# Loading and converting the second half's first weights during the first stage, with a reordered first half, front and slot, on one core

## The chip, the cores and the metric

One core of a Trainium2 chip runs the whole program. The metric is the time of one execution on the device, in microseconds; the time before is 2331.81 us, the median of three runs (2328.58 to 2332.75). Engines are called TensorE (PE in the rows; PEld is its weight load), VectorE (DVE), ScalarE (ACT), GpSimd (POOL) and SyncE (SP, which issues the DMAs). TensorE's clock has two levels here, 1.2 and 2.4 GHz; the rows give the granted clock as a share of the upper one.

## What is computed

x has 4 batches of 512 tokens with 128 channels, all float32. The first half is an attention with 16 heads of 8 channels and 4 predicted future keys a token, followed by an MLP; the second is 6 layers of a windowed attention (16 heads of 64, window 32) and a gated MLP.

```python
# first half
h = layernorm(x) ; q, k, v, f = split(h @ W_qkvf.T, 4)
s = q k' / sqrt(8), causal ; s_future = q . (conv(f) @ Wk')     # 4 more columns
p = softmax([s, s_future]) ; x1 = x + (p_causal v + p_future v_future) @ W_proj.T
x1 = x1 + gelu(layernorm(x1) @ W_ff1) @ W_ff2 ; x = layernorm(x + x1)
# second half, 6 layers
q, k, v = split(shift_tokens(x) @ Wqkv[l], 3)
q, k = rotary(l2norm(q) * qs), rotary(l2norm(k) * ks)           # with a position scale
a = softmax(8 * q k' over own and previous window, masked) v
x = x + a @ Wo[l]
a, gate = split(layernorm(shift_tokens(x)) @ W1[l] + b1, 2) ; x = x + (a * gelu(gate)) @ W2[l] + b2
out = layernorm(x_before + x)
```

## The kernel before

The order of every engine's work is written out by hand, with one list of instructions for each engine and counting semaphores between them (class `Signal`). A block (`nc.Block()`) ends with all engines waiting for one another. Activations lie with channels on the partitions and 512 tokens of a batch on the free axis.

`first_half` (from line 86) has five blocks. The first loads x and eleven constants on SP's queue (L212), then SP raises every signal to its first value; VectorE waits for all twelve loads and makes two bf16 copies (L221, L222). The second transposes x on TensorE (L231) and copies it with ScalarE (L238). The third, a loop of two rounds with two batches each, makes the layer norm (means by matmul L248, L252), the projections (L257, L260), the future keys and values (L269 to L290) and the largest future scores (L345 to L353). The fourth goes through the heads: a batch has 8 pairs of heads, a pair 3 units (query tiles 0 and 1, tile 2, tile 3, with 384, 384 and 512 columns a head). For a unit TensorE makes scores with a mask matmul (L391, L395), VectorE the largest value and the bias from it (L475, L479), ScalarE the exponentials (L455), TensorE the transposes (`turn`, L405), VectorE a copy (`keep_T`, L488) and TensorE the values (L419); TensorE's order is scores of unit u, turn of u-1, values of u-2. A masked query (`qm`, L377), two products per pair, and a masked value (`vm`, L371) come from GpSimd, which runs them in a loop over batches. The fifth block, a loop of two rounds, makes the future part, the output projection, the MLP and the norms (L520 to L647).

`second_half` (from L650) first has a block that loads four tables and stores x (L771, L772) and sets buffers to zero. Then one block holds all 24 rounds (6 layers of 4 batches) as front, 23 slots and a last round. A round makes 16 chunks of q and k (`project`, L950: each three float32r matmuls, the weights split in a high and a low part). ScalarE keeps each chunk and its square (L1238, L1241), SP swaps halves of channels by DMA (L827), GpSimd multiplies the swapped part by sine (`times_sin`, L885), VectorE the chunk by cosine (`times_cos`, L1398), and GpSimd adds the two (`rotated`, L892). `head_sums` (L956) sums four chunks' squares; from them come the norms (L1404 to L1412, L997) that scale the chunks (L1419). Two projections share two PSUM banks, so project i waits for the cosine product of chunk i-2. Value weights (`value_weights`, L972, kept by L1246) and 16 value windows (`weighted_values`, L984, kept by L1260) make the values. Attention goes by four groups g: mask matmuls and scores (L1009, L1017), `maxima` and `differences` (L1424, L1432), exponential (L1264), `totals` (row sums and their reciprocal, L1441, L1446), `divide` on GpSimd (L898), `turn` (L1034), a copy (L1270) and `values` (L1050). Then come the layer norm and MLP (L1062 to L1093).

The front runs round 0 to its scaled chunks: it loads the layer's weights, splits them on GpSimd (`tables`, L864, L866; the rotary tables times the gains, L872) and goes through the 16 chunks. A slot r interleaves attention and MLP of round r with the chunks of round r+1. A block of its own ends the program (final norm, transposes, store, L1556 to L1599).

Of the kernel before, what the change touches and what calls it, by code (L numbers as in the profile page):

```python
# [7 lines left out]
F32 = mybir.dt.float32  # L8
# [60 lines left out]
def build(nc, d, out, x1):  # L69
    with ExitStack() as ctx:  # L70
# [15 lines left out]
        first_half(nc, d, xT, ident, ident16, mean_w, eps_col, consts_in, consts_ok)  # L86
        second_half(nc, d, out, x1, xT, ident, ident16, mean_w, eps_col, out_stored)


def first_half(nc, d, xT, ident, ident16, mean_w, eps_col, consts_in, consts_ok):  # L90


    with ExitStack() as ctx:
# [38 lines left out]
        rT, num = z, newx  # L132

        qm = sb("a_qm", [P, 2, 2, T])
        vm = sb("a_vm", [P, 4, NT, P])
# [5 lines left out]
        probs = sb("a_probs", [P, 2, 2, T])  # L141
        pT = sb("a_pT", [P, 2, 2, T])
# [35 lines left out]
        pool_qm, pool_vm = sig("a_pool_qm", APAIRS), sig("a_pool_vm", 4)  # L178
        pe_s, dve_rmax, dve_nmax, act_exp = sig("a_pe_s", NU), sig("a_dve_rmax", NU), sig("a_dve_nmax", NU), sig("a_act_exp", NU)
# [10 lines left out]
        pool_seen = ctx.enter_context(nc.semaphore("a_pool_seen"))  # L190
        signals = [s for s in list(locals().values()) if isinstance(s, Signal)]

        def of(i, n, size):

            return bass.ds(i * (2 * size) + n * size, size)

        def part(b, size):

            return slice(b * size, (b + 1) * size) if isinstance(b, int) else bass.ds(b * size, size)
# [5 lines left out]
        with nc.Block() as block:  # L205
            @block.sync
            def _(sp):
                for dst, src in ((xtok, "x"), (ident[:], "ident"), (mean_w[:], "mean_w"), (cmask32[:], "a_cmask"),
                                 (headcol[:], "a_headcol"), (rowmask[:], "a_rowmask"), (lnv[:], "a_lnv"),
                                 (wT[:], "a_wT"), (bd[:], "a_bd"), (wproj[:], "a_wproj"), (wff1[:], "a_wff1"),  # L210
                                 (wff2[:], "a_wff2")):
                    sp.dma_start(dst, d[src]).then_inc(consts_in, 16)  # L212
                for s in signals:
                    sp.sem_inc(s.handle, s.per)
                sp.wait_ge(consts_in, 16 * 12)

            @block.vector
            def _(dve):
                nc.vector.memset(eps_col[:], LN_EPS).then_inc(consts_ok, 1)
                dve.wait_ge(consts_in, 16 * 12)  # L220
                nc.vector.tensor_copy(ident16[:], ident[:]).then_inc(consts_ok, 1)  # L221
                nc.vector.tensor_copy(cmask[:], cmask32[:]).then_inc(consts_ok, 1)  # L222

        with nc.Block() as block:
            @block.tensor
            def _(pe):

                pe.wait_ge(consts_in, 16 * 12)
                for n in range(NB):
# [4 lines left out]
            @block.scalar  # L234
            def _(act):
                for n in range(NB):
                    act.wait_ge(tr_done.handle, tr_done.at(0, n + 1))
                    nc.scalar.activation(xT[:, n * T:(n + 1) * T], bank[:, 0, n, :], ACT.Copy).then_inc(tr_kept.handle, 1)  # L238


        with nc.Block() as block:
            @block.tensor
            def _(pe):
                pe.wait_ge(tr_kept.handle, tr_kept.at(0, NB))
                with pe.Fori(0, NB // 2) as i:
                    for n in range(2):
                        pe.wait_ge(dve_fl.handle, dve_fl.at(i, n - 1))
                        nc.tensor.matmul(bank[:, n, 0, :], mean_w[:], xT[:, of(i, n, T)], start=True, stop=True)\  # L248
                            .then_inc(pe_mean.handle, 1)
                    for n in range(2):  # L250
                        pe.wait_ge(act_sq.handle, act_sq.at(i, n + 1))
                        nc.tensor.matmul(bank[:, n, 1, :], mean_w[:], sq[:, n, :], start=True, stop=True)\  # L252
                            .then_inc(pe_var.handle, 1)
                    for n in range(2):
# [29 lines left out]

                    for n in range(2):
# [10 lines left out]
            def _(act):  # L296
                with act.Fori(0, NB // 2) as i:
                    table()
                    for n in range(2):
                        act.wait_ge(dve_xc.handle, dve_xc.at(i, n + 1))  # L300
                        nc.scalar.activation(sq[:, n, :], xc[:, n, :], ACT.Square).then_inc(act_sq.handle, 1)
                    for n in range(2):
# [19 lines left out]
            def _(dve):  # L322
                with dve.Fori(0, NB // 2) as i:
# [19 lines left out]
                    for n in range(2):  # L343
# [9 lines left out]
                        nc.vector.tensor_scalar(most, most, -1.0, None, ALU.mult).then_inc(dve_nfl.handle, 1)  # L353

# [7 lines left out]
        with nc.Block() as block:  # L362
            @block.gpsimd
            def _(pool):
                with pool.Fori(0, NB) as b:
                    for p in range(APAIRS):
                        if p % 2 == 0:
                            i = p // 2
                            pool.wait_ge(pe_pv.handle, pe_pv.at(b, UP * (p + 2) - NU))
                            pool.sem_inc(pool_seen, 1)  # L370
# [1325 lines left out]
```

## Time and profile before

| | us |
|---|---|
| median of three runs | 2331.81 |
| the profiled execution, its own time | 2324.56 |
| its span, first to last instruction | 2322.7 |

| engine | busy us | share of the span |
|---|---|---|
| TensorE, matmul | 2017.6 | 87% |
| VectorE | 1361.5 | 59% |
| ScalarE | 1378.1 | 59% |
| GpSimd | 1277.5 | 55% |

The mean granted clock is 0.968 of the upper level. Busy time is an average over stages of different kinds, so it is read by stage; a busy TensorE needn't be TensorE at its peak, as its matmuls overlap.

### The profile page before, as it was taken

How to read it: one execution, taken by the hardware profiler on the slowest of the kernel's cores; microseconds unless marked ns; L12 is line 12 of the kernel's file. 1: busy time of each engine (PE TensorE's matmuls, PEld its weight loads, DVE VectorE, ACT ScalarE, POOL GpSimd, SP SyncE). 2: the span in 40 equal slices, each digit the busy share in tenths (PEclk: the TensorE clock that was granted, in tenths of full speed). 3: DMA queues.
4: the chain of work that ended last, by engine and by line, in shares of the span. 5: the costliest groups of instructions: out<-in, count | busy, mean ns of one | idle time of the engine just before them, and what ended most of it. 6: DMA issues, size and time to landing. Idle time of an engine off the chain costs nothing. (4 is left out here: it accounts for less than half of the span.)

```text
span 2322.7 us, 67575 instructions
## 1 busy us (share of the span) xinstructions
PE 2017.6 (87%) x28560; PEld 1107.5 (48%) x28656; DVE 1361.5 (59%) x1922; ACT 1378.1 (59%) x2392; POOL 1277.5 (55%) x628
## 2 busy tenths in 40 slices
PE   7888888675799999989999998999999998999986
PEld 5555555332344454444554445544445544445442
DVE  1277777642556656565566555565655665566652
ACT  3344444334566666667666667666667666676643
POOL 0122222206566875668755687666777658676540
PEclk9899999886899999999999999999999999999998
DMA  1000000005222333223332232322323323233201
GB/s 46 0 2 1 1 1 1 1 0 164 50 54 74 83 93 74 51 71 96 71 84 50 72 92 65 84 65 65 92 56 84 93 54 86 53 78 75 64 12 37
DMA packets 48632, 133.41 MB, mean 57 GB/s; under 512 B 15268, under 2 KB 18640, under 8 KB 46416
## 3 DMA queue, kind: packets, MB, share of 16 engines
q1 hardware_dynamic: 48336, 129.15, 22.5%
q8 instruction: 224, 3.67, 0.7%
q14 instruction: 72, 0.59, 0.1%
HBM read 26.34 MB, written 2.10 MB: 12 GB/s over the span
## 5 line engine op out<-in xcount | busy, mean ns | idle before, releaser
L885 POOL TENSOR_TENSOR part<-part,rot 128x1024 f32<-128x1024 f32 x192 | 456.5, 2378 | 366.1 <-DMA part<-raw 366.1
L892 POOL TENSOR_TENSOR qk<-part,qk 128x1024 f32<-128x1024 f32 x192 | 457.0, 2380 | 9.6
L984 PE MATMUL ps_b<-wvo,xs 128*32 128x512 f32 x3072 | 383.9, 602 | 13.3 <-ACT vw L1260 9.2
L1398 DVE TENSOR_TENSOR qk<-ps_a,rot 128x512 f32<-128x512 f32 x384 | 262.9, 690 | 192.7 <-ACT raw L1238 132.6
L1238 ACT ACTIVATE raw<-ps_a 128x512 f32<-128x512 f32 x384 | 226.0, 589 | 209.6 <-PE ps_a L950 206.2
L1260 ACT ACTIVATE vw<-ps_b 128x512 f32<-128x512 f32 x384 | 223.8, 595 | 170.2 <-PE ps_b L984 169.7
L898 POOL TENSOR_TENSOR prob<-prob,sinv 128x1024 f32<-128x1024 f32 x96 | 183.9, 1915 | 180.4 <-DVE sinv L1446 180.1
L1241 ACT ACTIVATE sqr<-raw 128x512 f32<-128x512 f32 x384 | 242.3, 631 | 36.7 <-ACT raw L1238 1.5
L455 ACT ACTIVATE a_probs<-a_bank,a_nmax 128x128 f32<-128x128 f32 (+3 forms) x256 | 132.2, 525 | 176.2 <-DVE a_nmax L479 176.1
L1050 PE MATMUL ps_o<-vw,probT 128*32 128x128 f32 x5952 | 195.4, 279 | 32.0 <-ACT probT L1270 28.9
L950 PE MATMUL ps_a<-xs_hi,wqk_hi 128*128 128x512 f32 x384 | 176.4, 459 | 35.5 <-POOL wqk_lo L866 22.4
L1050 PEld LDWEIGHTS ps_o<-vw,probT 128*32 128x32 f32 x5952 | 166.4, 112 | 83.9 <-ACT probT L1270 63.5
L377 POOL TENSOR_TENSOR a_qm<-a_qT,a_headcol 128x512 f32<-128x512 f32 x64 | 65.1, 1039 | 218.0 <-PE a_bank L395 218.0
L984 PEld LDWEIGHTS ps_b<-wvo,xs 128*32 128x32 f32 x3072 | 81.1, 109 | 208.5 <-ACT vw L1260 107.4
L1017 PEld LDWEIGHTS ps_a<-qk 64*32 64x32 f32 x12288 | 133.4, 105 | 49.8 <-issue 49.7
L1017 PE MATMUL ps_a<-qk 64*32 64x64 f32 x12288 | 150.5, 225 | 7.4 <-issue 7.4
L950 PE MATMUL ps_a<-xs_hi,wqk_lo 128*128 128x512 f32 x384 | 153.3, 399 | 0.0
L950 PE MATMUL ps_a<-xs_lo,wqk_hi 128*128 128x512 f32 x384 | 153.4, 399 | 0.0
L1441 DVE TENSOR_REDUCE ssum<-prob 128x16 f32<-128x1024 f32 x96 | 116.9, 1218 | 61.4 <-ACT prob L1264 61.4
L1419 DVE TENSOR_TENSOR qk<-qk,ps_a 128x512 f32<-128x512 f32 x192 | 123.3, 683 | 49.6 <-PE ps_n L997 19.6
L1084 PE MATMUL ps_a<-att,w 128*114 128x512 f32 x288 | 137.6, 615 | 14.0 <-DVE qk L1419 10.9
L950 PEld LDWEIGHTS ps_a<-xs_hi,wqk_hi 128*128 128x128 f32 x384 | 72.7, 189 | 160.8 <-issue 101.5
(179 smaller groups left out, 3413.7 us busy)
## 6 DMA issues: line engine op xcount, KB each, us to landing
part<-raw SPq DMA_DIRECT2D x768, 128.0 KB, 2.3
w_load<-in_b_wqk SPq DMA_DIRECT2D x6, 1024.0 KB, 5.1
rot<-in_b_rot SPq DMA_DIRECT2D x6, 1024.0 KB, 4.8
w_load<-in_b_wvT SPq DMA_DIRECT2D x6, 512.0 KB, 3.7
w_load<-in_b_wo SPq DMA_DIRECT2D x6, 512.0 KB, 4.6
w<-in_b_w SPq DMA_DIRECT2D x6, 342.0 KB, 2.9
w<-in_b_w SPq DMA_DIRECT2D x6, 171.0 KB
a_up<-in_x SPq DMA_DIRECT2D x1, 1024.0 KB, 4.8
```

The costliest lines, as they stand in the source:

```text
L885: nc.gpsimd.tensor_tensor(part[:, s, :, :], part[:, s, :, :], rot[:, side, 1:2, :].broadcast_to([P, 2, T]), ALU.mult).then_inc(pool_sin.ha ...
L892: nc.gpsimd.tensor_tensor(qk[:, c:c + 2, WIN:], part[:, s, :, :], qk[:, c:c + 2, WIN:], ALU.add)\
L898: nc.gpsimd.tensor_tensor(rows, rows, sinv[:, g % 2, :].unsqueeze(1).unsqueeze(3) .broadcast_to([P, 2, 16, WIN]), ALU.mult).then_inc(pool_ ...
L950: mm = nc.tensor.matmul(ps_a[:, 1, i % 2, :], w[:, ORDER[i], :], x[:], start=k == 0, stop=k == 2)
L984: mm = nc.tensor.matmul(ps_b[32 * j:32 * j + 32, w % 2, :], xs[:, r % 2, w * WIN:(w + 1) * WIN], wvo[:, j, :, :].rearrange("p g n -> p (g ...
L1017: mm = nc.tensor.matmul(ps_a[32 * w:32 * w + 32, 0, k, (2 * t + a) * 64:(2 * t + a + 1) * 64], qk[half, c, WIN + at:WIN + at + WIN], qk[ha ...
L1050: mm = nc.tensor.matmul(ps_o[32 * w:32 * w + 32, t * P:(t + 1) * P], probT[:, g % 2, n * P + w * WIN:n * P + (w + 1) * WIN], vw[:, win, g ...
L1084: mm = nc.tensor.matmul(ps_a[0:FC, m % 2, a, :], w1[:, a * FM + m, :], xn[:], start=True, stop=True)
L1238: nc.scalar.activation(raw[:, s, i % 2, :], ps_a[:, 1, i % 2, :], ACT.Copy).then_inc(act_raw.handle, 1)
L1241: nc.scalar.activation(sqr[:, i % SQUARES, :], raw[:, s, i % 2, :], ACT.Square).then_inc(act_sqr.handle, 1)
L1260: nc.scalar.activation(vw[:, w, :], ps_b[:, w % 2, :], ACT.Copy).then_inc(act_vw.handle, 1)
L1398: nc.vector.tensor_tensor(qk[:, ORDER[i], WIN:], ps_a[:, 1, i % 2, :], rot[:, side, 0, :], ALU.mult)\
```

## The change

Eight things are edited together.

- Nine buffers of the second half (`ahead`) are allocated for the whole program. To make room, `qm` and `vm`, `probs` and `pT` lie in buffers of the first stage (`up`, `prod`).
- The first three blocks become one. ident is loaded first, then x in four pieces with a semaphore each, `mean_w` and `lnv` after the second piece, the projections' weights after the fourth, the rest behind them. TensorE transposes batches 0 and 1, and 2 and 3 behind the first means; ScalarE keeps 2 and 3 between its squares.
- Behind that SP loads the q and k weights of layer 0, the rotary tables, gains and four tables of the second half; GpSimd splits the weights and multiplies the tables in this block; SP then loads the value and output weights into the freed buffer. VectorE's two bf16 copies and the copies of the mask and `spread` stand at the end of its list in this block.
- The masked queries are made by ScalarE, with a scale column (`one_head`), for pair p+1 behind the second unit of pair p. Each unit's exponentials signal head by head, and the transposes wait head by head.
- The second half's first block is gone; only the needed columns are set to zero.
- In the front TensorE starts with the value weights, the value windows follow the projections one by one, and VectorE does the sums of `rotated`.
- In a slot `head_sums` 0 stands behind `values` of group 0 (with the wait for the former round's MLP), `head_sums` 2 behind the last projection, and VectorE's cosine product 3 behind `totals` of group 0. The two mask matmuls of a group (128 rows, 128 columns of weights) become eight of 64 rows and 32 columns.
- Loops over batches are unrolled.

```diff
             @block.sync
             def _(sp):
-                for dst, src in ((xtok, "x"), (ident[:], "ident"), (mean_w[:], "mean_w"), (cmask32[:], "a_cmask"),
...
+                sp.dma_start(ident[:], d["ident"]).then_inc(ident_in, 16)
+                for n in range(NB):
+                    sp.dma_start(xtok[:, n * NT:(n + 1) * NT, :], d["x"][:, n * NT:(n + 1) * NT, :]).then_inc(x_in[n], 16)
...
                 for s in signals:
                     sp.sem_inc(s.handle, s.per)
...
+                sp.dma_start(w_load[:].rearrange("p c n -> p (c n)"), d["b_wqk"][0, :, :]).then_inc(w_in["wqk"], 16)
...
-                        for k, hd in enumerate(heads(p)):
-                            ins = nc.gpsimd.tensor_tensor(qm[:, p % 2, k, :], qT[:, bass.ds(b * T, T)],
-                                                          headcol[:, hd:hd + 1].broadcast_to([P, T]), ALU.mult)
-                        ins.then_inc(pool_qm.handle, 1)
...
                 def turn(b, u):
                     p, ts = units[u]
-                    pe.wait_ge(act_exp.handle, act_exp.at(b, u + 1))
                     pe.wait_ge(dve_pT.handle, dve_pT.at(b, u))
                     for k in range(2):
+                        pe.wait_ge(act_exp.handle, act_exp.at(b, 2 * u + k + 1))
...
+                def one_head(b, p):
+                    act.wait_ge(pe_s.handle, pe_s.at(b, UP * (p - 1)))
+                    for k, hd in enumerate(heads(p)):
+                        ins = nc.scalar.activation(qm[:, p % 2, k, :], qT[:, part(b, T)], ACT.Copy,
+                                                   scale=headcol[:, hd:hd + 1])
+                    ins.then_inc(act_qm.handle, 1)
...
+                        if u % UP == 1 and p + 1 < APAIRS:
+                            one_head(b, p + 1)
+                        elif u % UP == 1 and b + 1 < NB:
+                            one_head(b + 1, 0)
...
                         for k in range(2):
-                            nc.tensor.matmul(ps_a[:, 0, k, :], ident16[:], smask[:], start=True, stop=False,
-                                             skip_group_check=True)
+                            half = slice(64 * k, 64 * k + 64)
+                            for w in range(4):
+                                pick = 64 * k + 32 * min(w, 1)
+                                nc.tensor.matmul(ps_a[32 * w:32 * w + 32, 0, k, :], ident16[half, pick:pick + 32],
+                                                 smask[half, :], start=True, stop=False, skip_group_check=True)
...
                 def front():
+                    for j in range(4):
+                        value_weights(0, j)
+                    pe.wait_ge(act_wvo.handle, act_wvo.at(0, 4))
                     for i in range(NC):
                         project(0, i)
+                        if i >= HELD:
+                            weighted_values(0, i - HELD)
...
-                    pe.wait_ge(dve_ff.handle, dve_ff.at(r, 0))
-                    head_sums(rn, 0)
                     chunks(4, 6)
                     turn(r, 0)
                     scores(r, 2, 0)
                     scores(r, 2, 1)
                     chunks(6, 8)
                     values(r, 0)
+                    pe.wait_ge(dve_ff.handle, dve_ff.at(r, 0))
+                    head_sums(rn, 0)
                     head_sums(rn, 1)
...
                     values(r, 1)
-                    head_sums(rn, 2)
                     chunks(12, 14)
                     turn(r, 2)
                     chunks(14, NC)
+                    head_sums(rn, 2)
                     values(r, 2)
...
+                    def rotated(j):
+                        s, c = j % RING, ORDER[2 * j]
+                        dve.wait_ge(pool_sin.handle, pool_sin.at(0, j + 1))
+                        dve.wait_ge(dve_cos.handle, dve_cos.at(0, 2 * j + 2))
+                        nc.vector.tensor_tensor(qk[:, c:c + 2, WIN:], part[:, s, :, :], qk[:, c:c + 2, WIN:], ALU.add)\
+                            .then_inc(pool_qk.handle, 1)
...
                     differences(r, 0)
-                    cos(2, 4)
+                    cos(2, 3)
                     totals(r, 0)
+                    cos(3, 4)
```

## Rows read from the trace of the kernel before

**Rows 1.** Busy time by stage: stretch, its length, busy per engine, TensorE's granted clock, DMA.
```profile
104.70:431.80 327.10, 280.45 (x2688) 183.13 (x2688) 241.83 (x332) 146.15 (x521) 84.79 (x80) 0.97 0.01 1
431.80:524.80 93.00, 61.02 (x136) 26.48 (x136) 46.78 (x49) 32.72 (x38) 14.96 (x4) 0.82 0.00 0
524.80:605.80 81.00, 44.26 (x240) 20.00 (x240) 25.79 (x41) 36.82 (x60) 50.53 (x24) 0.70 0.41 118
605.80:2239.50 1633.70, 1494.26 (x24218) 790.31 (x24312) 992.59 (x1425) 1098.09 (x1696) 1119.42 (x512) 1.00 0.30 73
```

**Rows 2.** Timeline of the first stage: start, length, engine, line, operation, idle before.
```profile
5.47 0.91 SPq L212 DMA_DIRECT2D a_wff<-in_a_wff  x2
10.18 0.23 DVE L221 CAST ident<-ident 128x128 bf16<-128x128 f32 x1 [9.31 <-DMA a_wff<-in_a_wff]
15.84 1.98 PE L248 MATMUL a_bank<-xT,mean_w 128*128 x4 [1.33 <-PEq L224]
22.40 2.84 PE L257 MATMUL a_bank<-a_h,a_wT 128*128 128x512 f32 x6 [1.89 <-DVE a_h L332]
...
104.94 1.28 ACT L203 ACT_TABLE_LOAD   x1 [8.19 <-PEq L241]
108.78 1.22 PE L391 MATMUL a_bank<-a_kT,a_qm 32*128 32x128 f32 x6 [5.65 <-POOL a_qm L377]
```

**Rows 3.** Costliest groups: count, busy, mean ns of one, idle before and releaser.
```profile
L892 POOL TENSOR_TENSOR qk<-part,qk 128x1024 f32<-128x1024 f32 x192 | 457.0, 2380 | 9.6
L1260 ACT ACTIVATE vw<-ps_b 128x512 f32<-128x512 f32 x384 | 223.8, 595 | 170.2 <-PE ps_b L984 169.7
```

**Rows 4.** Timeline among the heads, one pair and the next one's start.
```profile
197.68 2.04 POOL L377 TENSOR_TENSOR a_qm<-a_qT,a_headcol 128x512 f32<-128x512 f32 x2 [8.23 <-PE a_bank L395]
198.79 0.94 DVE L479 SCALAR_TENSOR_TENSOR a_nmax<-a_rmax,a_nflmax 128x2 f32<-128x2 f32 x1
201.27 1.09 PE L405 MATMUL a_bank<-ident,a_probs 128*128 128x128 f32 x8 [1.15 <-ACT a_probs L455]
205.23 0.16 DVE L479 SCALAR_TENSOR_TENSOR a_nmax<-a_rmax,a_nflmax 128x2 f32<-128x2 f32 x1
207.32 2.04 POOL L377 TENSOR_TENSOR a_qm<-a_qT,a_headcol 128x512 f32<-128x512 f32 x2 [7.61 <-PE a_bank L395]
```

**Rows 5.** TensorE's waits among the heads: total, times, longest, in us.
```profile
PE a_bank L405 <- ACT a_probs L455: 34.9, 32, 1.6
```

**Rows 6.** Timeline of the front of the second half.
```profile
532.60 1.28 ACT L1212 ACT_TABLE_LOAD   x1 [8.58 <-PEq L766]
544.65 0.77 PE L950 MATMUL ps_a<-xs_hi,wqk_hi 128*128 128x512 f32 x1 [22.40 <-POOL wqk_lo L866]
592.40 0.50 PE L997 MATMUL ps_a<-parts,spread 32*128 32x512 f32 x2
605.84 0.79 PE L950 MATMUL ps_a<-xs_hi,wqk_hi 128*128 128x512 f32 x1 [2.63 <-DVE qk L1419]
```

**Rows 7.** Timeline of one slot.
```profile
1034.95 1.92 PE L984 MATMUL ps_b<-wvo,xs 128*32 128x512 f32 x16
1039.03 1.04 ACT L1264 ACTIVATE prob<-prob 128x1024 f32<-128x1024 f32 x1
1041.25 1.21 DVE L1441 TENSOR_REDUCE ssum<-prob 128x16 f32<-128x1024 f32 x1
1041.42 1.07 PE L956 MATMUL ps_n<-sqr,headsum 128*32 128x512 f32 x8 [1.09 <-ACT sqr L1241]
1044.80 1.09 PE L1034 MATMUL ps_b<-ident,prob 128*128 128x128 f32 x8 [0.71 <-POOL prob L898]
1054.84 0.38 PE L1009 MATMUL ps_a<-smask,ident 128*128 128x512 bf16 x1
1055.15 1.56 PE L1017 MATMUL ps_a<-qk 64*32 64x64 f32 x128
1069.33 1.09 PE L1034 MATMUL ps_b<-ident,prob 128*128 128x128 f32 x8 [0.70 <-POOL prob L898]
```

More of the change, by code:

```diff
@@ L205, in first_half, with _ @@
         with nc.Block() as block:
+            @block.gpsimd
+            def _(pool):
+                pool.wait_ge(w_in["wqk"], 16)
+                pool.wait_ge(act_up.handle, act_up.at(0, 2))
+                pool.sem_inc(pool_seen, 1)
+                source = w_load[:].rearrange("p c n -> p (c n)")
+                hi = wqk_hi[:].rearrange("p c n -> p (c n)")
+                nc.gpsimd.tensor_scalar(hi, source, 1.0, 0.0, ALU.mult, ALU.add).then_inc(pool_split, 1)
+                pool.wait_ge(pool_split, 1)
+                nc.gpsimd.tensor_tensor(wqk_lo[:].rearrange("p c n -> p (c n)"), source, hi.bitcast(F32), ALU.subtract)\
+                    .then_inc(pool_split, 1)
+                pool.wait_ge(w_in["rot"], 16)
+                pool.wait_ge(w_in["gains"], 16)
+                for n in range(4):
+                    table = rot[:, n // 2, n % 2, :]
+                    nc.gpsimd.tensor_tensor(table, table, gains[:, n:n + 1].broadcast_to([P, T]), ALU.mult)\
+                        .then_inc(pool_table, 1)
+                pool.wait_ge(pool_table, 4)
@@ L296, in _, with keep_channels @@
             def _(act):
-                with act.Fori(0, NB // 2) as i:
-                    table()
+                def keep_channels(n):
+                    act.wait_ge(tr_done.handle, tr_done.at(0, n + 1))
+                    nc.scalar.activation(xT[:, n * T:(n + 1) * T], bank[:, 0, n, :], ACT.Copy).then_inc(tr_kept.handle, 1)
+                table()
+                keep_channels(0)
+                keep_channels(1)
+                act.wait_ge(consts_ok, 1)
+                for i in range(NB // 2):
                     for n in range(2):
@@ L322, in _ @@
             def _(dve):
-                with dve.Fori(0, NB // 2) as i:
+                nc.vector.memset(eps_col[:], LN_EPS).then_inc(consts_ok, 1)
+                dve.wait_ge(norm_in, 16 * 2)
+                for i in range(NB // 2):
                     for n in range(2):
@@ L515, in _ @@
             def _(pool):
-                with pool.Fori(0, NB // 2) as i:
+                for i in range(NB // 2):
                     for n in range(2):
@@ L530, in _ @@
             def _(pe):
-                with pe.Fori(0, NB // 2) as i:
+                for i in range(NB // 2):
                     def ln_mean(k, src, src_done, at):
@@ L571, in _ @@
             def _(act):
-                with act.Fori(0, NB // 2) as i:
+                for i in range(NB // 2):
                     def ln(k, at):
@@ L598, in _ @@
                 nc.vector.reciprocal(rsum[:], rsum[:]).then_inc(dve_rsum, 1)
-                with dve.Fori(0, NB // 2) as i:
+                for i in range(NB // 2):
                     def centre(k, src, at):
@@ L1102, in front @@
                     head_sums(0, NQUAD - 1)
-                    for j in range(4):
-                        value_weights(0, j)
-                    for w in range(NW - HELD):
-                        weighted_values(0, w)
                     for q in range(NQUAD):
@@ L1300, in front @@
                 def front():
-                    act.wait_ge(c_ok, 6)
                     table()
+                    act.wait_ge(c_ok, 4)
                     shift(0)
                     high_part(0)
+                    for j in range(4):
+                        keep_weights(0, j)
                     shift(1)
@@ L1551, in _ @@
             def _(dve):
-                with dve.Fori(0, NB // 2) as i:
+                for i in range(NB // 2):
                     for n in range(2):
@@ L1568, in _ @@
             def _(pe):
-                with pe.Fori(0, NB // 2) as i:
+                for i in range(NB // 2):
                     for n in range(2):
@@ L1585, in _ @@
                 nc.scalar.preload_act_table_set("natural_log_exp_and_others")
-                with act.Fori(0, NB // 2) as i:
+                for i in range(NB // 2):
                     for n in range(2):
@@ L1602, in _ @@
             def _(sp):
-                with sp.Fori(0, NB // 2) as i:
+                for i in range(NB // 2):
                     for n in range(2):
```

191 lines of the change are left out of this document (95 added, 96 removed).

## The prediction

> **What bounds the kernel now.** I read the busy times by stage first [rows 1]. Four stretches matter: the projections of the first attention up to 104.7 us, its heads (104.7 to 431.8), the front of the second half (524.8 to 605.8) and its 23 repeated slots (605.8 to 2239.5). In the slots TensorE is busy 1494 of 1634 us, with the granted clock at 1.00, so they are TensorE's, and what can go there is only its waits and its instructions. Among the heads it is busy 280 of 327 us. In the front it is busy 44 of 81 us, and nothing there is at its limit: that is a chain of waits. The second view is the timeline of each stretch, to see which wait ends last; the third is the view of waits, to see how often a wait comes back.
>
> **The start, A.** Before, TensorE waits until all twelve loads have landed (VectorE's cast at 10.18 shows that moment) and its first mean starts at 15.84 [rows 2]. After, x goes in four pieces behind ident alone. But the shared semaphores of the stage are still raised by SP after its load issues, and now their users run in the same block: fifteen issues stand ahead of the raising instead of twelve, at 0.46 us each [rows 2], so ScalarE's first copy can't start before about 7.8 us. One copy (0.6, [rows 3]) and up to 1 us of raised semaphores later the mean starts, at 8.7 to 9.8 us, 6 to 7 sooner. Two copies of the other x pieces now stand between ScalarE's squares and its logarithms, about 1 us on the path to the projections, and TensorE's work is thinner there, so its clock may stay on the lower level for a while (not shown; 0 to 3 us). I take 4.5 us of gain. Against it: VectorE's four casts move from the start to the end of the stage, behind its last reduction, where the next block waits for them; one of 128 columns took 0.23 [rows 2], two of the four have four times the columns (between 0.23 and 0.92 each), so about 1.4 us. The heads then start without GpSimd's products: from 104.94 to 108.78 it was 3.8 us [rows 2], now a table load of 1.28 and two activations of 0.6 to 0.8, near 2.8. Sum of A: -4.5 + 1.4 - 1.0 = **-4.1** (-1 to -8). The splitting of the weights and the tables run on GpSimd, idle in this stage, and the loads on a DMA queue that carries nothing else: nothing.
>
> **The heads, B.** A pair of heads takes 9.64 us (197.68 to 207.32), and in each TensorE stops once, 1.15 us, before the transposes of the widest unit, for ScalarE's exponentials [rows 4]; the waits show 32 such stops, 34.9 us [rows 5]. Why are these late? VectorE's small maximum ahead of them took 0.94 us at 198.79 and 0.16 in the next unit. It ends just when GpSimd's two products end (197.68 + 2.04) [rows 4]: an instruction of VectorE with both inputs in SBUF stood still while GpSimd ran. The change takes those products to ScalarE, so 0.78 us goes from the path, and it signals the two heads' exponentials apart, so the transposes of the first head wait for half of them, some 0.8 us sooner. Together 1.6, more than the 1.15. What is late next: TensorE itself, 9.64 - 1.15 = 8.5 us a pair. ScalarE gets two more activations of 0.6 (0.8 if a scale column is dear), in the gap ahead of the widest unit's exponentials (it is busy 146 of 327 us in this stretch, [rows 1]); they are needed by the next pair's scores by VectorE's and ScalarE's order some 0.3 us later than they are ready. 32 pairs at about 1.0 us: **-32** (ends -20, if ScalarE becomes late in its turn, and -38, if the batch changes gain too). Stage three, to 524.8, is only unrolled, and the timeline shows no gap at its loop's turn: 0.
>
> **The front, C.** Before, the table load is at 532.60, eight us after the stage began, behind the block that loads constants and stores x; the first projection waits 22.40 us, until GpSimd has split the weights, and starts at 544.65 [rows 6]. After, the block and the loads are gone; the table load starts near 525, then three activations, four copies of the value weights and the two pairs of products they wait for: about 8.5 us at 0.6 each [rows 3], so projections start near 533.5, 11 us sooner. Then, before, sixteen GpSimd products and sums of 2.38 us [rows 3] fill the time to the first norms at 592.40, 47.8 us after the first projection, and four rounds of norms end at 605.84, 13.4 later [rows 6]. After, VectorE does the eight sums, and TensorE weaves the fourteen value windows into the projections. One window is 8 matmul records, 0.96 us (16 in 1.92, [rows 7]), a projection about 0.7: 31 to 33 us in all, then the last swap, its product, the sum and the norm chain, about 8: first norms near 574, the slot's first projection near 587.5, on the clock of before. **-18** (ends -22 and -6). The lower end is the standstill of [rows 4]: VectorE's sum has both inputs in SBUF, so each may stand still for a product of 2.38. By the order it needn't, since the sum waits for the product of its own pair and the next product waits for its swap. The Trainium skill (SBUF — State Buffer, "Who interferes with whom") says that such an instruction and GpSimd's reads exclude one another for a whole instruction. Row 198.79 agrees for the heads; the same rule speaks against this edit, and gives the second rival its mechanism.
>
> **The slots, D.** Three edits, 23 times. First, the sums of squares of quad 0 move behind the values of group 0: the wait of 1.09 at 1041.42 goes [rows 7]. It isn't all won, since TensorE's sixth projection needs VectorE's fourth cos product, which the second edit puts behind the row totals. Second, that order: the totals begin when the exponential ends (1039.03 + 1.04) and not at 1041.25, and the cos product follows with no wait; by VectorE's order the pair of them ends about 0.4 us sooner, and with it GpSimd's division, for which the turn at 1044.80 waits 0.71 [rows 7]. Net 0.4 us. Third, the mask: two full matmuls, of which the trace keeps the second record, from which to the scores are 0.31 us (1054.84 to 1055.15); I put the pair at 0.5. Now eight of 64x32, each 512 columns. If all eight run side by side, as one stream, 0.25; if like the value windows (1.92 for 16 records of 512 columns in column tiles), 0.96. The scores have the mask's new form and run 128 records of 64 columns in 1.56 [rows 7], but they are two records a product, which must follow one another, and the mask is one. I take 0.3, a saving of 0.2. The Trainium skill (TensorE: Matmul & The Clock Gate, "Measured speedup vs the span model") gives one matmul's time and 4 ns per further tile, by which the eight take some 0.25 (an estimate) and the saving is 0.25. Only groups 0 and 2 are on the path: behind group 1 TensorE waits for that cos product, behind group 3 for GpSimd's division (0.70 at 1069.33, [rows 7]), whose start moves only as far as group 2's totals do. So 0.4 + 0.35 = 0.75 a slot: **-17** (ends -28, and +11 at 0.96 a group). The late part of a slot, from the last sums of squares to the norms, is unchanged.
>
> **The end.** Four masks in the last round and an unrolled loop: **-1**.
>
> **Sum.** -4 - 32 - 18 - 17 - 1 = -72 us, against the profiled execution's 2324.6 (its span is 2322.7): 2252. That run was 7.2 us below the median 2331.8, so I forecast **2259** for a median.
>
> **Rivals.** (1) The masks run two at a time: 0.96 a group. For it speaks the value windows' rate; against it that a mask product is one record. Slots +11 instead of -17: 2287. (2) VectorE's sums in the front collide with GpSimd's products: 6 to 8 times 2.38 more, front -3: 2274. (3) ScalarE becomes the bound among the heads: some 0.6 us a pair won instead of 1.0: 2271. (4) Slower: the eight masks run one after another and nothing absorbs them: 8 x 0.25 = 2.0 a group, +1.5, four times a slot, less 0.4: +5.6 x 23 = +129, so 2259 + 17 + 129 = 2405. It decides from 1.2 us a group (the other stages win 55, 2.4 a slot; with the 0.4 of the order 2.8, over four groups 0.7 on top of 0.5). Against it: 128 score records of 64 columns in 1.56 us are 12 ns each, less than half of what the rate of 512 columns in some 0.22 gives one alone. That the early loads don't hide is not a case: nothing else uses their queue.
>
> **Numbers.** Forecast 0.60, rival (1) 0.20, (2) 0.11, (3) 0.06, (4) 0.03. The range reaches to rival (1) above and to the large ends of B, D, C and A below (2259 - 6 - 11 - 4 - 4 = 2234): 2234 to 2288. Faster by over 0.2%, which is what a measurement of this kernel can tell from no change, 0.96; within it 0.01; slower 0.03, rival (4).
>
> **What would show it.** First scores near 104.7; a pair of heads at 8.5 to 8.7 us, with the small maximum at 0.16 throughout and no stop of 1.15; first projection of the second half some 8 to 9 us behind its stage's start, and the front 62 to 63 us long instead of 81; slots of 70.3 us on the average instead of 71.0 (1633.7 by 23), with a mask group at 0.3. Wrong would be: a mask group near 1 us, exponentials late behind ScalarE's new activations, sums of 2 us or more on VectorE in the front, or a longer spell on the lower clock.

## The result and the profile after

The changed kernel takes 2263.71 us (median of four runs, 2257.76 to 2267.07) beside 2330.19 for the kernel before on the same chip: ratio **0.9713**, 95% interval 0.9686 to 0.974. The forecast was 2259 (2234 to 2288). The profiled execution of the changed kernel took 2267.07 us, the longest of its four; its span is 2265.3, 57.4 less than before, while the medians differ by 66.5.

Where the 57.4 came from, stage by stage (start and end from the rows of this section and of [rows 1, 2, 6]):

| stretch | before | after | difference | predicted |
|---|---|---|---|---|
| A: to the first scores of the heads | 108.8 | 106.6 | -2.2 | -4.1 |
| B: heads, to the first transpose of stage three | 331.5 | 295.4 | -36.1 | -32 |
| stage three and C: to the slots' first projection | 165.6 | 148.9 | -16.7 | -18 |
| D: 23 slots | 1633.7 | 1630.4 | -3.3 | -17 |
| last round and end | 83.2 | 84.1 | +0.9 | -1 |

The busy time by stage, as in [rows 1]; the second and third stretch together are stage three and the front:

```profile
106.58:401.95 295.37, 280.87 (x2688) 180.79 (x2688) 221.32 (x336) 183.07 (x583) 25.18 (x17) 0.96 0.01 1
401.95:495.79 93.84, 67.89 (x169) 32.77 (x169) 41.42 (x50) 36.93 (x46) 8.58 (x3) 0.79 0.05 17
495.79:550.81 55.02, 37.60 (x208) 13.32 (x209) 32.92 (x43) 30.61 (x52) 20.44 (x9) 0.81 0.34 77
550.81:2181.20 1630.39, 1478.19 (x24870) 807.58 (x24878) 986.97 (x1426) 1097.14 (x1696) 1119.75 (x512) 0.99 0.30 73
```

Among the heads TensorE is now busy 281 of 295 us. In the slots it is busy 16 us less than in [rows 1], but the slots are only 3.3 us shorter: what its instructions saved came back as waits, and the granted clock is 0.99 instead of 1.00 (the section on the slots has both). That is the one large difference from the prediction.

The start and the front, in the timeline of the changed kernel (compare [rows 2, 6]):

```profile
11.21 1.08 ACT L334 ACTIVATE xT<-a_bank 128x512 f32<-128x512 f32 x2 [9.19 <-SPq L250]
11.95 3.75 PE L276 MATMUL a_bank<-xT,mean_w 128*128 128x512 f32 x4 [5.53 <-ACT xT L334]
106.58 1.65 PE L436 MATMUL a_bank<-a_kT,a_up 32*128 32x128 f32 x8 [5.30 <-ACT a_up L495]
...
401.95 1.11 PE L607 MATMUL a_bank<-ident,a_fT 128*128 128x128 f32 x4 [8.88 <-DVE a_rx L671]
487.81 1.28 ACT L1242 ACT_TABLE_LOAD   x1 [1.01 <-PEq L571]
495.79 0.80 PE L976 MATMUL ps_a<-xs_hi,wqk_hi 128*128 128x512 f32 x1 [0.69 <-ACT wvo L1276]
535.72 1.26 POOL L906 TENSOR_TENSOR xs_lo<-xs,xs_hi 128x512 fp32r<-128x512 f32 x1
535.82 2.25 DVE L1513 TENSOR_TENSOR qk<-part,qk 128x1024 f32<-128x1024 f32 x1
535.95 0.79 PE L1023 MATMUL ps_a<-parts,spread 32*128 32x512 f32 x2 [4.90 <-DVE parts L1445]
550.81 0.79 PE L976 MATMUL ps_a<-xs_hi,wqk_hi 128*128 128x512 f32 x1 [2.63 <-DVE qk L1452]
```

From the timeline of the kernel before, the one further row that the table needs, the end of its heads:

```profile
440.27 1.12 PE L549 MATMUL a_bank<-ident,a_fT 128*128 128x128 f32 x4 [9.15 <-DVE a_rx L613]
```

ScalarE's first copy waits for SP's raising until 11.21, later than I had it. The first projection comes 8.0 us behind the table load of the second half and the first norms 40.2 behind the projection.

The heads, one pair (compare [rows 4]): the pair takes 206.30 - 197.78 = 8.52 us, the small maximum 0.16, and there is no stop.

```profile
197.71 0.16 DVE L537 SCALAR_TENSOR_TENSOR a_nmax<-a_rmax,a_nflmax 128x2 f32<-128x2 f32 x1
197.78 0.92 PE L436 MATMUL a_bank<-a_kT,a_up 32*128 32x128 f32 x8
206.22 0.16 DVE L537 SCALAR_TENSOR_TENSOR a_nmax<-a_rmax,a_nflmax 128x2 f32<-128x2 f32 x1
206.30 0.92 PE L436 MATMUL a_bank<-a_kT,a_up 32*128 32x128 f32 x8
```

The timeline of one slot of the changed kernel (compare [rows 7]):

```profile
1049.19 0.41 PE L1038 MATMUL ps_a<-smask,ident 64*32 64x512 bf16 x8
1049.42 1.62 PE L1046 MATMUL ps_a<-qk 64*32 64x64 f32 x128
1058.24 0.50 PE L976 MATMUL ps_a<-xs_hi,wqk_hi 128*128 128x512 f32 x1 [1.24 <-DVE qk L1431]
1059.68 1.09 PE L1063 MATMUL ps_b<-ident,prob 128*128 128x128 f32 x8 [0.47 <-POOL prob L926]
1078.64 0.51 PE L976 MATMUL ps_a<-xs_hi,wqk_hi 128*128 128x512 f32 x1 [0.78 <-DVE qk L1431]
1080.48 2.39 POOL L920 TENSOR_TENSOR qk<-part,qk 128x1024 f32<-128x1024 f32 x1
1081.11 0.25 DVE L1479 RECIPROCAL sinv<-ssum 128x16 f32<-128x16 f32 x1
1082.81 1.93 POOL L926 TENSOR_TENSOR prob<-prob,sinv 128x1024 f32<-128x1024 f32 x1
1084.80 1.09 PE L1063 MATMUL ps_b<-ident,prob 128*128 128x128 f32 x8 [1.74 <-POOL prob L926]
```

TensorE's waits in all slots of the changed kernel (total, times, longest):

```profile
PE ps_b L1063 <- POOL prob L926: 53.6, 46, 2.2
PE ps_a L976 <- DVE qk L1431: 39.4, 42, 1.2
...
PE ps_a L1046 <- issue: 11.2, 10, 1.6
```

The masks do what they should: eight of them take 0.23 us (1049.19 to 1049.42). The stall ahead of the sums of squares (1.09, [rows 7]) is gone, but the sixth projection waits 1.24 for VectorE's cosine product, and the turn of group 3, which waited 0.70 before, waits 1.74 for GpSimd's division. That division could begin at 1081.36, when its reciprocal is there; it begins at 1082.81, because GpSimd has a sum of the next round's rotation in hand (1080.48, 2.39).

### The profile page after: what moved, and what is told of

It is laid out like the page before. It is cut to its first block and busy times, and to the rows that moved or that the text cites. A ratio compares the mean times of both kernels' runs of the same rounds, so it can differ in the third digit from the quotient of the medians.

```text
span 2265.3 us, 68490 instructions
## 1 busy us (share of the span) xinstructions
PE 2004.4 (88%) x29232; PEld 1123.7 (50%) x29232; DVE 1337.6 (59%) x1930; ACT 1411.7 (62%) x2454; POOL 1194.9 (53%) x556
## 5 line engine op out<-in xcount | busy, mean ns | idle before, releaser
L920 POOL TENSOR_TENSOR qk<-part,qk 128x1024 f32<-128x1024 f32 x184 | 438.4, 2383 | 9.0
L509 ACT ACTIVATE a_prod<-a_bank,a_nmax 128x128 f32<-128x128 f32 (+3 forms) x256 | 132.0, 524 | 102.2 <-DVE a_nmax L537 92.2
L1046 PE MATMUL ps_a<-qk 64*32 64x64 f32 x12288 | 154.2, 231 | 11.4 <-issue 11.2
L1046 PEld LDWEIGHTS ps_a<-qk 64*32 64x32 f32 x12288 | 150.6, 108 | 20.1 <-issue 15.1
L1063 PE MATMUL ps_b<-ident,prob 128*128 128x128 f32 x768 | 106.6, 284 | 57.2 <-POOL prob L926 57.2
L422 POOL TENSOR_TENSOR a_up<-a_v,a_rowmask 128x512 f32<-128x512 f32 x16 | 20.2, 1269 | 259.4 <-PE a_bank L464 203.1
```

Source lines behind the costliest of these rows:

```text
L920: nc.gpsimd.tensor_tensor(qk[:, c:c + 2, WIN:], part[:, s, :, :], qk[:, c:c + 2, WIN:], ALU.add)\
L1046: mm = nc.tensor.matmul(ps_a[32 * w:32 * w + 32, 0, k, (2 * t + a) * 64:(2 * t + a + 1) * 64], qk[half, c, WIN + at:WIN + at + WIN], qk[ha ...
```

## Experiments

All kernels are made from the changed kernel; slots_old and the last four differ from it in several things, the others in one. Times are medians of five or six runs (of four for the changed kernel), ratios are to the kernel before on the same chip in the same stretch. Runs of different groups are compared by their ratios; 0.001 is 2.3 us, and each interval is 3.5 to 7 us to either side.

| kernel | us | ratio | 95% |
|---|---|---|---|
| changed kernel | 2263.71 | 0.9713 | 0.9686 to 0.974 |
| slots_old | 2269.21 | 0.9764 | 0.9741 to 0.9786 |
| masks_old | 2260.42 | 0.9724 | 0.9704 to 0.9743 |
| order_old | 2264.83 | 0.9741 | 0.972 to 0.9761 |
| divide_first | 2231.51 | 0.9609 | 0.9586 to 0.9631 |
| products_pool | 2292.57 | 0.9848 | 0.9819 to 0.9878 |
| exps_together | 2279.24 | 0.9797 | 0.9773 to 0.9821 |
| front_sums_pool | 2261.70 | 0.9718 | 0.9693 to 0.9744 |
| signals_first | 2257.57 | 0.9716 | 0.9688 to 0.9744 |
| three_edits | 2224.04 | 0.9574 | 0.9555 to 0.9593 |
| three_edits_old_masks | 2232.99 | 0.96 | 0.9585 to 0.9616 |
| exps_early | 2207.15 | 0.9477 | 0.9456 to 0.9497 |
| exps_early_old_masks | 2206.13 | 0.9489 | 0.9475 to 0.9504 |

### The slots: masks, order, division

slots_old undoes all three edits of the slots, masks_old the masks alone, order_old the two moves alone:

```diff
 # masks_old, slots_old (with the mask table of before)
-                            for w in range(4):
-                                pick = 64 * k + 32 * min(w, 1)
-                                nc.tensor.matmul(ps_a[32 * w:32 * w + 32, 0, k, :], ident16[half, pick:pick + 32],
...
+                            nc.tensor.matmul(ps_a[:, 0, k, :], ident16[:], smask[:], start=True, stop=False,
 # order_old, slots_old
+                    head_sums(rn, 0)
                     chunks(4, 6)
...
+                    head_sums(rn, 2)
                     chunks(12, 14)
...
-                    cos(2, 3)
-                    totals(r, 0)
-                    cos(3, 4)
+                    cos(2, 4)
+                    totals(r, 0)
```

> The changed kernel with all three edits of the slots undone (two full mask products, sums of squares and cos products in the old order). Changed kernel: 2264 us. By the prediction's term D each slot is 0.75 us longer: 2281. By the new theory (the first half of a slot ends with GpSimd's division of group 3, which is fixed 11 us before by group 2's exponential, and that moved only 0.56 us between the two traces): about 0.5 a slot, 2276. By a rival (the masks' 46 further instructions a slot cost TensorE as much in fetching as they win): 2264 or a little less.

> The changed kernel with the two full mask products, the new order kept. By the prediction 0.35 us a slot: 2272. By the new theory the groups 0 and 2 stand ahead of group 2's exponential, 0.27 us each, and the other two are absorbed by waits: 0.54 a slot, 2276. By the rival of the fetching: no change, 2264, with fewer pauses of TensorE that the profile puts down to issue (14 us of them in the changed kernel, 9 before).

> The changed kernel with the old order of the sums of squares on TensorE and of the cos products on VectorE, the new masks kept. By the prediction 0.4 us a slot: 2273. By the new theory nothing, 2264: the sums of squares of quad 0 now stand ahead of the eighth projection, so group 2's exponential comes no sooner, and the stall of 1.09 ahead of the sums comes back as one of 1.24 ahead of the sixth projection.

To see what an edit does inside a slot I took from each trace, for its slots, the time from the first scores to the turns of group 0 and group 3, and from there to the next slot's first scores; these are the medians, in us, with TensorE's pauses among the scores that the view of waits puts down to issue (total over the run):

| kernel | to turn 0 | to turn 3 | from turn 3 on | pauses in scores |
|---|---|---|---|---|
| before | 11.36 | 36.18 | 33.68 | 7.4 |
| slots_old | 11.36 | 36.14 | 33.68 | 6.2 |
| masks_old | 10.23 | 35.82 | 33.67 | 3.8 |
| order_old | 11.47 | 36.15 | 33.46 | 12.9 |
| changed kernel | 10.35 | 36.53 | 33.46 | 11.2 |
| divide_first | 10.33 | 34.50 | 33.48 | 12.0 |
| exps_early | 9.63 | 33.60 | 33.46 | 16.1 |

All three edits together are worth 0.9764 - 0.9713, 12 us by the ratios (4 to 20 with both intervals), 3 by the traces of before and after; 17 were predicted. The order is worth 9 us with the old masks (0.9764 against 0.9724, 2 to 16): the prediction's 0.4 a slot, and there my second theory (the new theory of the expectations), by which it was worth nothing, falls. With the new masks it is 6 (0.9741 against 0.9713), not clear of the intervals. The masks are worth 5 us in the old order and 3 in the new, neither clear of its interval. Behind the turn of group 3 every trace with new masks is 0.2 us shorter, 5 us in 23 slots. Ahead of it the pairs differ: order_old is as long as slots_old, the changed kernel 0.7 longer than masks_old, and in the two later pairs below the new masks are 0.1 to 0.2 shorter.

The medians hide the clock. In the trace of the changed kernel TensorE's clock falls to the lower level seven times in the slots, for 3.4 us each, 10 to 16 us behind a slot's first scores. One such spell, and the stretch ahead of it:

```profile
624.20:634.59 10.39, 8.67 (x302) 5.44 (x301) 8.62 (x12) 6.68 (x11) 4.39 (x3) 1.00 0.38 86
634.59:638.01 3.42, 3.42 (x100) 2.88 (x103) 3.39 (x6) 2.80 (x4) 3.42 (x2) 0.50 0.73 168
```

The four kernels below whose slots are those of the changed kernel (products_pool, exps_together, front_sums_pool, signals_first) have seven to nine spells in their traces; before, slots_old, masks_old and order_old have none, beyond the end of one from the front. The slots of masks_old and of order_old:

```profile
545.00:2170.00 1625.00, 1483.59 (x24255) 800.22 (x24348) 987.75 (x1426) 1102.49 (x1696) 1120.39 (x512) 1.00 0.30 73
550.52:2180.00 1629.48, 1481.08 (x24860) 790.71 (x24860) 992.13 (x1425) 1095.08 (x1696) 1120.25 (x512) 1.00 0.30 73
```

I compared slots of the same number. Those without a spell are 0.55 us shorter in the five traces than in before and slots_old; with all slots taken, 0.11. So, as an estimate from these lengths, the three edits win 13 us and the spells take 10 of them back. By the same comparison the masks win 0.16 a slot in the new order where no spell falls (masks_old against the five), 0.53 and 0.37 in the two later pairs, and 0.03 in the old order. What brings the spells on was not tried: the new masks alone don't (order_old), nor does the new order alone (masks_old).

The rest meets waits, and TensorE pauses among the scores for longer in all. From the waits of slots_old, with full masks:

```profile
PE ps_a L1043 <- issue: 6.2, 8, 1.3
```

and from those of order_old, which differs in the masks alone:

```profile
PE ps_a L1046 <- issue: 12.9, 11, 1.7
```

With the new masks a slot has 1074 matmul records (median) instead of 1046. That the further instructions cause the pauses fits all pairs, but isn't shown.

divide_first tests the other half of the theory, that the first half of a slot ends with GpSimd's division of group 3:

```diff
                     times_sin(rn, 3)
-                    rotated(rn, 3)
                     divide(r, 3)
+                    rotated(rn, 3)
```

> The changed kernel with one exchange on GpSimd in every slot: the division of group 3 ahead of the rotation's sum of pair 3 instead of behind it. By the new theory the turn of group 3, which waits 1.74 us for that division, comes about 1.4 us sooner (the reciprocal that the division needs is ready 1.45 before the division starts), and TensorE runs on behind it without a gap: 23 x 1.4 = 32 us, 2232. By the rival (a slot is TensorE's, waits only change places, or the delayed sum is late for the scaling): 2264 within 5.

It took 2231.51, as expected: 0.9713 to 0.9609 is 24 us, the medians differ by 32. The division now follows its reciprocal, the turn waits 0.35 instead of 1.74 and comes 2.0 us sooner by the medians (1.4 in slots of the same number without a spell; this trace has three spells), and what follows takes as long as before (33.48). So the wait was the bound, and the delayed sum is late for nobody:

```profile
1065.52 0.25 DVE L1479 RECIPROCAL sinv<-ssum 128x16 f32<-128x16 f32 x1
1065.85 1.91 POOL L926 TENSOR_TENSOR prob<-prob,sinv 128x1024 f32<-128x1024 f32 x1 [1.06 <-DVE sinv L1479]
1067.82 1.09 PE L1063 MATMUL ps_b<-ident,prob 128*128 128x128 f32 x8 [0.35 <-POOL prob L926]
```

### The heads

```diff
 # products_pool
-                    for k, hd in enumerate(heads(p)):
-                        ins = nc.scalar.activation(qm[:, p % 2, k, :], qT[:, part(b, T)], ACT.Copy,
+                        for k, hd in enumerate(heads(p)):
+                            ins = nc.gpsimd.tensor_tensor(qm[:, p % 2, k, :], qT[:, part(b, T)],
...
 # exps_together
+                    pe.wait_ge(act_exp.handle, act_exp.at(b, 2 * u + 2))
                     for k in range(2):
-                        pe.wait_ge(act_exp.handle, act_exp.at(b, 2 * u + k + 1))
```

> The changed kernel with the two products of each pair of heads back on GpSimd, the exponentials still signalled head by head. By the prediction's term B the small maximum of VectorE takes 0.94 again instead of 0.16 (0.78 a pair), of which signalling apart hides some 0.4, since the first head's exponential is ready about 0.8 before the second's and the stop was 1.15: 32 x 0.35 to 0.45, 11 to 14 us, 2276. By the rival (the maximum was late for another reason than GpSimd's products): it stays at 0.16 and the time at 2264.

> The changed kernel with the transposes of a unit waiting for both heads' exponentials again, the products on ScalarE. By term B the stop of 1.15 less the 0.78 won at the small maximum is left, 0.37 a pair: 12 us, 2276. By the rival (the products alone removed the stop): 2264.

products_pool is 31 us slower by the ratios, 23.5 by the spans of the profiled executions; from the first scores to stage three its trace has 316.7 us instead of 295.4, 0.67 a pair. A pair of its timeline:

```profile
212.82 2.04 POOL L429 TENSOR_TENSOR a_up<-a_qT,a_headcol 128x512 f32<-128x512 f32 x2 [4.94 <-PE a_bank L447]
213.93 0.94 DVE L540 SCALAR_TENSOR_TENSOR a_nmax<-a_rmax,a_nflmax 128x2 f32<-128x2 f32 x1
214.80 0.94 DVE L549 COPY a_prod<-a_bank 128x768 f32<-128x768 f32 x1
215.83 1.23 PE L457 MATMUL a_bank<-ident,a_prod 128*128 128x128 f32 x8 [0.57 <-DVE a_prod L549]
```

The small maximum is at 0.94 again and ends with GpSimd's second product (212.82 + 2.04), so its cause is shown. It costs more than I expected because VectorE's next instruction, the copy of the former unit's transposes, is late too, and TensorE waits for that (0.57; 21.8 us in 29 waits over the heads, 4.1 in 7 in the changed kernel), whatever is signalled apart. The Trainium skill (SBUF — State Buffer, "Who interferes with whom") says that a VectorE instruction with both inputs in SBUF contends with a GpSimd instruction that reads SBUF, and that what they share is an exclusive lock. This row agrees, 0.16 against 0.94.

exps_together is 20 us slower by the ratios, 10.7 by the spans, 13.4 in the stretch of the heads, 0.42 a pair where 0.37 was expected: TensorE waits 0.46 for the second head's exponential.

```profile
206.47 1.06 PE L450 MATMUL a_bank<-ident,a_prod 128*128 128x128 f32 x8 [0.46 <-ACT a_prod L509]
```

21.3 and 13.4 make 34.7 of the 36.1 us that the heads won; a run with both undone was not made.

### The front and the start

```diff
 # front_sums_pool
                         times_sin(0, j)
+                        rotated(0, j)
...
-                        if j:
-                            rotated(j - 1)
 # signals_first
+                for s in signals:
+                    sp.sem_inc(s.handle, s.per)
                 for dst, src in ((wT, "a_wT"), (bd, "a_bd")):
```

> The changed kernel with the eight sums of the rotation in the front back on GpSimd, behind its products. By the prediction's term C they are what made the front long: sixteen operations of 2.38 from 503.65 on end near 542 instead of 536, and the front is about 6 us longer: 2270. By the rival from the trace of the changed kernel: the first norms (535.95) hang on the sums of squares and not on the rotation, and the scaling of the last chunks comes at 548 anyway, so 2264 to 2266, and what shortened the front is the earlier start and the woven value windows.

> The changed kernel with SP raising the shared semaphores of the first stage right behind the loads of x, ahead of nine other loads. In the changed kernel ScalarE's first copy waits for that until 11.21, behind load issues that end at 7.8 and about 3 us of raising. By my reading the copy starts near 7.2, 4 us sooner, and the heads with it: 2260. By the rival (the later loads, now 3 us later, or a longer spell on the lower clock take it back): 2264.

front_sums_pool has the ratio of the changed kernel (0.9718): VectorE's sums, to which term C gave a part of its gain, win nothing. In the trace its first norms come 38.7 us behind the first projection (495.46), not 40.2, and the slots' first projection 52.4, not 55.0, so the sums cost 2.6 (about 2 against the other traces that have them, with 54.2 to 54.7):

```profile
534.14 0.79 PE L1024 MATMUL ps_a<-parts,spread 32*128 32x512 f32 x2 [3.77 <-DVE parts L1446]
547.87 0.80 PE L977 MATMUL ps_a<-xs_hi,wqk_hi 128*128 128x512 f32 x1 [2.64 <-DVE qk L1453]
```

In the changed kernel the last sum takes 2.25 instead of 1.23, beside GpSimd's low part (535.72), and the first scaling stands behind it. That is the second rival's mechanism, once instead of eight times.

signals_first brings the first mean to 8.16 instead of 11.95, but the first scores only to 105.66 instead of 106.58. The time is unclear (0.9716 against 0.9713, 6 us by the medians). Over more traces it is clearer: the heads start at 105.6 to 108.8 (mean 106.3) in the five with the early raising, at 106.6 to 112.7 (mean 109.2) in the eight with the late one. In signals_first the other 2.9 us were lost to the clock. The busy times from 90 to 100 us in the changed kernel, with a granted clock of 0.94:

```profile
90.00:100.00 10.00, 10.00 (x87) 10.00 (x86) 1.20 (x3) 3.27 (x2) 0.00 (x0) 0.94 0.01 2
```

and the same stretch in signals_first, with 0.58, while TensorE was busy throughout in both:

```profile
90.00:100.00 10.00, 10.00 (x57) 10.00 (x56) 1.20 (x3) 1.15 (x1) 0.00 (x0) 0.58 0.00 0
```

### Together, and a faster kernel

three_edits joins divide_first, front_sums_pool and signals_first. exps_early adds, on ScalarE in a slot:

```diff
-                    chunks(2, 3)
+                    keep_raw(rn, 2)
                     exps(r, 0)
+                    keep_square(rn, 2)
...
-                    chunks(10, 14)
+                    chunks(10, 13)
+                    keep_raw(rn, 13)
                     exps(r, 3)
+                    keep_square(rn, 13)
```

(group 2 the same way), and two more runs have the old masks.

> The changed kernel with three edits together: the division of group 3 ahead of the sum of pair 3 in the slots (alone 2231.5), the front's sums back on GpSimd (in the trace alone the front from its first projection was 2.6 us shorter: 49.0 instead of 51.6), and the shared semaphores of the first stage raised early (heads 0.9 sooner). If they add up: about 2228. By the rival, that the two small ones are noise of the lower clock's spells: 2231.

> The same with the two full mask products a group instead of eight. By the prediction's term D 0.35 us a slot slower: 8 us above the run with the new masks. By the theory of the fetching (in all traces with the new masks TensorE pauses 12 to 16 us for issue, in those with the old ones 6 to 9): the new masks give back what they win, so the same within 3 us or a few us faster.

> The three edits, new masks, and on ScalarE the exponentials of groups 0, 2 and 3 put between the copy and the square of the chunk ahead of them instead of behind the square (0.6 us). If the chain exponential, totals, reciprocal, division, turn sets the first half of a slot, the turn of group 0 comes 0.6 sooner and the turn of group 3, which still waits 0.35, does not wait: 0.4 to 0.9 a slot, 10 to 20 us below the run of three edits. By the rival (TensorE is the bound now, and the squares are late for its sums): the same.

> The run with the early exponentials, with the two full mask products a group. By the prediction's term D 8 us above the one with the new masks; by the theory of the fetching the same within 3 us or a few us faster; if TensorE is now the bound, the new masks must win here if anywhere.

The two small edits add 8 us to divide_first (0.9609 to 0.9574). The early exponentials win 23 more (0.9574 to 0.9477), a little over what was expected: turn 0 comes 0.7 sooner than in divide_first, and the turn of group 3 no longer waits, as the waits of exps_early count 24 for the division instead of 46:

```profile
PE ps_b L1064 <- POOL prob L926: 18.9, 24, 2.9
```

The new masks are worth 6 us in one pair and 3 in the other (0.96 against 0.9574, 0.9489 against 0.9477). Four pairs now point the same way by the ratios, none alone beyond its interval, with a mean of 4 us; by the medians of these two pairs it is 9 and -1, so the 4 us are not sure. exps_early is 5.2% under the kernel before (0.9456 to 0.9497) and 2.4% under the changed one; it and exps_early_old_masks (2207.15 and 2206.13 us) are the fastest here, and can't be told apart.

## Why the prediction was right, and where not

The forecast was 4.7 us from the median. B and C came out near their size; A was half of what I took, D a fifth to two thirds. The sum was -72; the two profiled executions differ by 57, the medians by 66.5.

- **A, mis-sized: -2.2 instead of -4.1.** The step that failed is what stands behind "ScalarE's first copy can't start before about 7.8": I counted SP's fifteen load issues and gave the raising behind them up to 1 us. In signals_first the raising stands behind the last load of x (issued by 3.98) and the copy starts at 7.41, so some 3.4 us pass with it. The -2.2 isn't sure either: the other seven traces with this first stage start their heads at 107.1 to 112.7, beside 108.8 in the one trace of the kernel before, the late ones at a lower granted clock (rows in the last section).
- **B, right: -36.1 for -32.** The pair takes 8.52 (8.5 to 8.7 was said), the small maximum 0.16, and TensorE is the bound. I took 1.0 a pair for a difference of 1.12. ScalarE's two further activations made nobody late (rival 3).
- **C, the sum right, a reason wrong: -16.7 for -18, with stage three** (16 to 21 in the eight traces with these stages; the granted clock is 0.80 in the changed kernel's, 0.83 in masks_old's, which has 21). The earlier first projection (8.0 us behind the table load) and the 40 us from there to the norms are as worked out. But the sums on VectorE were no part of it; the norms hang on the sums of squares, and the rotation was ready in time on GpSimd too. The 1.4 us that the norms take longer (14.9 instead of 13.4) is mostly the collision.
- **D, wrong: -3 by the traces, 12 by the ratios, for -17.** The order came out at its 0.4 a slot with the old masks, 9 us. The masks' 0.35 a slot was the mis-sized term: about 4 us instead of 8. The group itself takes 0.23, even less than the 0.3 that I took, so rivals 1 and 4 are out; the full pair, which I had put at 0.5, takes 0.53 where a trace has both of its records (three_edits_old_masks, 1045.53 to 1046.06). The Trainium skill (TensorE: Matmul & The Clock Gate, "Measured speedup vs the span model") gives one matmul's time and 4 ns for each further tile, from which I estimated 0.25 for the group. The trace, with 0.23, is near it. What failed is the step from a group to a slot, "Only groups 0 and 2 are on the path": group 0's mask is, and brings 0.2 behind turn 3, but ahead of turn 3 most of the saving is lost, to the wait for GpSimd's division, to longer pauses among the scores and to the spells of the lower clock. I had written that the wait behind group 3 moves only as far as group 2's totals do, and then didn't let it bound the sum. And D took the clock as full: a longer spell on the lower level stood among the signs of being wrong, but in no term of the slots. There it cost about 10 us by the estimate above.

```profile
1045.53 0.60 PE L1036 MATMUL ps_a<-smask,ident 128*128 128x512 bf16 x2
1046.06 1.30 PE L1044 MATMUL ps_a<-qk 64*32 64x64 f32 x106
```

- **The end: +0.9 for -1.** The last round's largest wait, for ScalarE's copies ahead of the values, is 9.7 us in both traces, and the granted clock of the stretch is 0.80 instead of 0.83. That these hide the shorter masks is argued, not shown.

## What to carry to other kernels

Before you count a saving once per loop turn, find the one wait that ends last in that turn and ask whether the saving lies ahead of its start; here an exchange of two GpSimd instructions, which the profile showed as an operand ready 1.45 us before its use, was worth more than all three edits of the slots. An instruction that someone waits for goes ahead of one that nobody needs yet, on every engine: that rule alone gave the division and the exponentials, 24 and 23 us. Before you call a saving lost to a wait, compare the granted clock of the stretch: 0.99 instead of 1.00 was about 10 us here. And counting what an engine issues before a step includes its semaphore increments: 3.4 us here.

## What was not expected of the hardware

TensorE pauses for 0.3 to 2.2 us inside a run of 128 score products, for nothing that the profile shows, in every trace, and longer in all in those with eight small masks a group: 8.6 to 16.1 us among the scores in the nine traces with the new masks, 3.8 to 9.9 us in the five with full masks. Whether it is the number of instructions or their place right ahead of the scores was not tried. The clock's lower level comes and goes between executions of nearly the same first stage (0.94 and 0.58 at the same place above). slots_old, whose first stage is that of the changed kernel, starts its heads at 112.7 instead of 106.6, so a gain of 3 us there is hidden. The stage from 20 us on, in the changed kernel and in slots_old:

```profile
20.00:106.58 86.58, 78.58 (x385) 53.49 (x385) 23.43 (x34) 29.19 (x31) 13.08 (x9) 0.92 0.03 13
20.00:112.66 92.66, 84.36 (x385) 57.78 (x385) 23.77 (x34) 29.60 (x31) 13.08 (x9) 0.86 0.03 12
```
